# Moving the turning of three chunks of each middle block into the next gate stage

## What was changed

For blocks 1 and 2, chunks four, five and six are sent at steps 53, 59 and 65 (before 39, 47 and 55) and their high parts written from steps 60, 66 and 71 (before 38 + 8 = 46, 54 and 60). Chunks one to three keep their steps. VectorE writes the low parts of these three chunks behind its first three `take_gate` of the next block, where before it wrote those of four and five within `take_up` and only that of six in the next gate. Blocks 0 and 3 stay as they are.

```diff
 SENT_0 = (16, 20, 24, 32, 36, 43)
 CAST_0 = (21, 25, 29, 37, 41, 47)
+SENT = (15, 23, 31, 53, 59, 65)
+CAST = (22, 30, 38, 60, 66, 71)
@@ def sent_at(b, n):
-    first = SENT_0 if b == 0 else [KH * (j + 2) - 1 for j in range(NJ)]
+    first = SENT_0 if b == 0 else SENT if b < NB - 1 else [KH * (j + 2) - 1 for j in range(NJ)]
     at = [(j, n - f) for j, f in enumerate(first)]
@@ def cast_at(b, n):
-    first = CAST_0 if b == 0 else [KH * (j + 2) + (6 if j < NJ - 1 else 4) for j in range(NJ)]
+    first = CAST_0 if b == 0 else CAST if b < NB - 1 else \
+        [KH * (j + 2) + (6 if j < NJ - 1 else 4) for j in range(NJ)]
     return [(j, n - f) for j, f in enumerate(first) if f <= n < f + NT]
@@ def take_up(b):
                     if j == 0:
                         norm_bias(b - 1)
-                    else:
+                    elif j <= NJ - 3 or b == NB - 1:
                         turned(b, j - 1)
@@ the vector engine's order
                 if b > 1:
                     for j in range(NJ):
                         take_gate(b, j)
-                        if j == 0:
-                            turned(b - 1, NJ - 1)
+                        if j < 3:
+                            turned(b - 1, NJ - 3 + j)
                         if j < 2:
                             for t in (2 * j, 2 * j + 1):
                                 tokens(b - 2, t)
```

## The computation

```python
s = silu(x @ w_gate.T)                       # I = 2752
s = s with the I/2 entries of least |s| in each row set to 0
h = s * (x @ w_up.T)
x = layernorm(x + h @ w_down.T)
gate, up = silu(lora(x, w1q, a1, b1)), lora(x, w3q, a3, b3)   # lora: tiled weight plus rank 2
x = layernorm(x + lora(gate * up, w2q, a2, b2))
```

## Where the time went without the edit

| | before |
|---|---|
| time, median of 3 (lowest to highest) | 1863.2 us (1861.94 to 1866.89) |
| the profiled execution: its time, its span | 1862.13 us, 1860.2 us |
| TensorE busy | 1840.7 us, 99% |
| VectorE, ScalarE, GpSimd busy | 1468.3, 719.9, 957.5 us |
| VectorE idle before its low parts of turned squares (L1329), ended by ScalarE's high parts | 73.4 us, 38 times |
| granted clock of TensorE | 0.998 |
| DMA over the span | 258.65 MB, mean 139 GB/s |

### One profiled run, no edit

The page is one execution under the profiler, slowest core; times in us unless marked ns, Lnnn a source line. Parts: engine busy times, 40 slices in busy tenths (PEclk is TensorE's granted clock), DMA queues, the critical chain, the costliest instruction groups (busy, mean ns, idle before and its releaser), DMA issues.

```text
span 1860.2 us, 23661 instructions
## 1 busy us (share of the span) xinstructions
PE 1840.7 (99%) x8584; PEld 1533.3 (82%) x8584; DVE 1468.3 (79%) x2077; ACT 719.9 (39%) x1177; POOL 957.5 (51%) x705
## 2 busy tenths in 40 slices
PE   9999999999999999999999999999999999999998
PEld 8898888978889789888888988888887777777776
DVE  2138899988988695898878768988588899889973
ACT  4346544474233434722343365233323232223312
POOL 5446697546655854465466545554568232023410
PEclk9999999999999999999999999999999999999999
DMA  4333248734377743334786334366953112312212
GB/s 147 93 101 97 86 147 236 204 98 142 97 232 227 226 129 104 113 128 131 236 256 195 93 107 142 98 212 193 278 179 141 35 46 101 135 62 77 102 46 91
DMA packets 123511, 258.65 MB, mean 139 GB/s; under 512 B 13860, under 2 KB 35876, under 8 KB 120168
## 3 DMA queue, kind: packets, MB, share of 16 engines
q1 hardware_dynamic: 118784, 240.34, 41.7%
q10 hardware_dynamic: 4608, 16.78, 2.2%
HBM read 215.65 MB, written 41.42 MB: 138 GB/s over the span
## 4 chain that ended last, share of the span: by engine, by line
PE 83%; POOL 5%; DVE 5%; ACT 4%; DMA 3%; issue 1%; SPq 0%; POOLq 0%; DVEq 0%; ACTq 0%
PE banks L1596 28%; PE banks L1597 27%; PE banks L1598 27%; POOL wl L659 3%; ACT junka L815 2%; DMA w_in_place<-in_wg 2%; DVE junkx L1083 1%; PE banks L1788 1%; POOL xTl L659 1%; ACT wh L766 1%; POOL w2l L659 1%; DMA w_in_place<-in_wd 0%; DVE qa L1125 0%; POOL w L688 0%; PE banks L1801 0%
## 5 line engine op out<-in xcount | busy, mean ns | idle before, releaser
L659 POOL TENSOR_TENSOR wl<-w_in_place,wh 128x512 fp32r<-128x512 f32 (+2 forms) x552 | 751.8, 1367 | 573.1 <-ACT wh L766 571.9
L766 ACT CAST wh<-w_in_place 128x512 fp32r<-128x512 f32 (+2 forms) x560 | 329.0, 589 | 724.2 <-DMA w_in_place<-in_wg 281.2
L1596 PE MATMUL banks<-wh,xTh 128*128 128x512 f32 (+2 forms) x1536 | 565.0, 368 | 5.4 <-POOL wl L659 5.3
L1598 PE MATMUL banks<-wh,xTl 128*128 128x512 f32 (+2 forms) x1536 | 563.2, 367 | 0.0
L1597 PE MATMUL banks<-wl,xTh 128*128 128x512 f32 (+2 forms) x1536 | 563.1, 367 | 0.0
L1596 PEld LDWEIGHTS banks<-wh,xTh 128*128 128x128 f32 x1536 | 288.3, 188 | 51.4 <-POOL wl L659 9.6
L1598 PEld LDWEIGHTS banks<-wh,xTl 128*128 128x128 f32 x1536 | 288.3, 188 | 40.1
L1597 PEld LDWEIGHTS banks<-wl,xTh 128*128 128x128 f32 x1536 | 288.3, 188 | 39.6
L1596 PE MATMUL banks<-wh,hTh 128*128 128x512 f32 x672 | 263.2, 392 | 2.2 <-POOL wl L659 2.1
L1598 PE MATMUL banks<-wh,hTl 128*128 128x512 f32 x672 | 262.2, 390 | 0.0
L1597 PE MATMUL banks<-wl,hTh 128*128 128x512 f32 x672 | 262.2, 390 | 0.0
(11 more groups left out here) (151 smaller groups left out, 2194.9 us busy)
## 6 DMA issues: line engine op xcount, KB each, us to landing
w_in_place<-in_wd SPq DMA_DIRECT2D x176, 256.0 KB, 2.7
w_in_place<-in_wg SPq DMA_DIRECT2D x128, 256.0 KB, 3.0
w_in_place<-in_wu SPq DMA_DIRECT2D x128, 256.0 KB, 2.7
turning<-squares SPq DMA_DIRECT2D x16, 1024.0 KB, 5.1
landed<-turning SPq DMA_DIRECT2D x64, 256.0 KB, 3.9
w_in_place<-in_w SPq DMA_DIRECT2D x54, 256.0 KB, 2.9
x_in_place<-in_xT SPq DMA_DIRECT2D x32, 256.0 KB, 5.2
y<-in_xtok SPq DMA_DIRECT2D x4, 2048.0 KB, 8.5
```

Of the source, the lines that this page charges most:

```text
L659: nc.gpsimd.tensor_tensor(lo, landed, hi.bitcast(F32), ALU.subtract).then_inc(done, 1)
L766: nc.scalar.copy(hi, piece).then_inc(hi_done, 1)
L1596: nc.tensor.matmul(dst, ah, bh, start=start, stop=False)
L1598: return nc.tensor.matmul(dst, al, bh, start=False, stop=stop)
```

## Timing with the edit

The edit cost 0.52% of the run time.

The changed kernel took 1872.13 us (median of 20 runs, 1866.44 to 1882.97), the kernel before 1862.93 us (20 runs, 1858.56 to 1866.89). The ratio is 1.0052, 95% interval 1.0041 to 1.0063: slower by about half a percent, 9.2 us between the medians. The profiled execution took 1870.25 us with a span of 1868.3 us.

A forecast was written before the change was run, and what follows sets the result against it. The prediction took TensorE to bound the kernel: 1863.2 us before, less 2 us of idle time at full DMA engines, plus 1 us for the two gates, gives 1862.2 us, in 1858 to 1868 us.

The forecast's parts named there:

- only 2.6 us of idle time in two gates can be won: Gates of blocks 2 and 3: TensorE idles 1.7 + 0.9 us; 2 us taken off the time for this.
- VectorE has slack: Same two gates: no TensorE wait ends on VectorE, so shorter VectorE waits are worth nothing by themselves.
- 8 MB in ten steps: Gate steps 11 to 20: weights, two chunks, factor rows and tokens through one queue, 308 GB/s against 247 to 314 moved.
- the ring covers the lag: Same steps: lag of some 2 us, under the five-piece ring's 13 us less 3.0 us for a weight's landing.
- The term of 1 us: Added to the forecast time for the two gates together, against the 2 us taken off.
- The way to the slower side: Both gates: squares transfers pile up with tokens, weights over ten us late, ring dry 3 to 4 us, about 1870; slower 0.12.

## Review

### Why the prediction was wrong

Main cause of the measured outcome: SyncE issues all loads in one order and stands in it at each store of a token sum until VectorE has that sum. The change put other work ahead of the sums on VectorE, so the hold at the first of these stores grew from 3.4 to 10.2 us in the gate of block 3 and from 5.6 to 7.5 us in the gate of block 2, and just before it weights landed in 7.0 us where they had landed in 3.1 us. The five-piece ring of weights did not cover both. Moving SyncE's stores of the token sums four to six steps later (and with them two token loads that wait for these stores), with the squares where the change put them, brought the changed kernel from 1.0052 back to 0.9996 [0.9985, 1.0007] of the kernel before; the same move in the kernel before gave 0.9993 [0.9981, 1.0005], so the loss belongs to the moved squares and the early stores together.

- **TensorE bounds the kernel and only 2.6 us of idle time in two gates can be won.** Right. That idle time at the start of the gates went away: TensorE was busy for the whole of 590 to 640 us, where it had lacked 1.7 us.
- **VectorE has slack, as no TensorE wait ends on it.** This is the step that failed. It is true of direct waits and was read as if there were no others. SyncE waited 20.4 and 8.6 us for VectorE's token sums in the two gates already in the kernel before, in the waits of the queue itself, which the prediction did not look at. The ring covered them. With the low parts of chunks four and five put ahead of these sums, behind high parts that ScalarE writes only after it has waited for a weight, the first sum of the gate of block 3 was stored at 1012.2 us instead of 1005.3 us, and 12.0 us passed between two weight loads. In the gate of block 2 the holds hardly grew in all (20.4 to 21.3 us), but the first and the last two of them did, and TensorE lost 1.6 and 1.7 us behind these.
- **8 MB in ten steps are 308 GB/s, near what the queue carries, and the ring covers the lag, for 1 us in all.** The load was right: 318 GB/s at 620 to 630 us. The lag was mis-sized: 3.0 us from issue to landing, a median of the whole span, was used for a stretch in which it was 7.0 us. The term of 1 us stands against 9.4 us of idle time measured in the two gates. Late landing without holds would have been a small part of that: with the stores later, weights landed in 8.8 us in that stretch and TensorE idled 1.6 + 1.1 us. It equals the gain at the gates' start within what the runs resolve.
- **The way to the slower side: transfers pile up, 3 to 4 us idle in each gate, 1870 us.** Near in size (4.3 and 5.1 us of idle, 1872 us) but not in mechanism. Weights landed some 4 us later than before and not more than ten, and at the last stores of block 2's gate, where TensorE idled 1.7 us, they landed in 2.6 us. With 1.9 MB of other loads taken out of each of these gates, a third of the loss remained (1.0018 [1.0008, 1.0027]) behind a hold of 7.7 us.
- **Not in the prediction: the clock.** After 3.9 us without matmuls the granted clock was 0.72 over 6 us, 1.7 us more at that place. The kernel before lost 1.7 us in the same way near its 1429 us, so the clock does not add to the difference of the two profiled executions.

Of the 8.1 us between the profiled spans 5.3 arose around the gate of block 3, where the hold was longest. The gaps of the changed kernel in the two gates, 9.2 us in sum, divide so: 2.1 us fall ahead of the first holds' end, where weights already issued land late; 1.6 and 3.9 us stand behind the first holds; 1.7 us behind the last two stores of block 2's gate, which held 11.0 us together where they had held 9.5 us. Holds of 8.7 and 8.1 us made on purpose in the kernel before, with weights landing in 3.1 us, opened gaps of 1.6 and 1.0 us and cost 1.0013 [1.0003, 1.0023]. By the estimate that a gap is the hold less 7.1 us, the hold alone gives 3.1 of the 3.9 us and 0.4 of the 1.6 us. What the runs leave open is how the rest divides between weights that land late ahead of the hold (the ring enters it with less lead) and the four returns of chunk six and the token tile that go out among the first weights behind it. Moving these returns alone was not tried.

In "DMA: Bandwidth & Descriptors", section "Anatomy of one DMA — SWDGE (gpsimd) path", the Trainium skill states that DMA engines do not wait on semaphores and that any such wait happens on the issuing sequencer before dispatch. The trace agrees, here for loads issued by SyncE: no weight was issued between 1001.63 and 1012.24 us, while the DMA share at 1004 to 1012 us was 0.14.

### What to carry to other kernels

Where one engine issues prefetches and also waits for results in its order, list its own waits before moving work: an engine with slack on TensorE's side may be the one that holds the prefetches. Size a ring by the landing time in the stretch in question, not by the median of the span, and add it to the longest hold; two holds with a single load between them count nearly as one. Put a store that waits for a computed result late enough in the issue order that the result is there; here four to six steps later made it free.

### What the runs showed of the hardware

The length of a gap in TensorE's work did not tell by itself whether the clock would fall. In the changed kernel a gap of 3.9 us was followed by a stretch at 1.2 GHz that cost 1.7 us. In the kernel before a gap of 1.8 us was followed by one of the same cost (0.83 over 10 us), and so was a gap of 2.9 us in the changed kernel with shortened loads. But a gap of 1.8 us at 1439 us of the changed kernel, and one of 2.5 us in the kernel with chunks five and six late, were followed by a clock of 1.00. "TensorE: Matmul & The Clock Gate" of the Trainium skill, section "Part 1: The HAM clock gate", states that the array's default state is throttled and that activity releases it. The traces agree in this: each of these slow stretches stands behind a gap and ended while TensorE worked on.

At a DMA share of 1.0 (256 KB loads among others of 192 to 768 KB) a 256 KB load took 7.0 to 8.8 us to land instead of 3.1 us, at 312 to 320 GB/s in place of 254 GB/s over the same 16 us: some 25% more traffic doubled the time to landing and more.
